# A two-layer macaron block on one core: the expert layer's small tables turned and copied inside the main block

## The chip, the cores and the metric

The kernel runs on one core of one Trainium2 chip. The metric is the device time of one execution in microseconds (us), from launch to end. Engines are named as in the profile: PE is TensorE, PEld its weight loads, DVE is VectorE, ACT is ScalarE, POOL is GpSimd, SP is SyncE, which here only starts DMA transfers.

## The reference

Four layers follow each other on `x` (8 batches of 512 rows of 256 numbers). Only the first, the expert layer with its attention, is touched:

```python
x = x + 0.5 * ffn(_layernorm(x), gate_w, gate_b, rms_w, w1, b1, w2, b2)   # 8 experts, all of them computed
x = x + attn(_layernorm(x), Wq, bq, Wk, bk, Wv, bv)
x = x + 0.5 * ffn(_layernorm(x), ...)                                     # the same weights again
x = x + 0.5 * routed(_layernorm(x), ...); x = x + latent_attn(_layernorm(x), ...); x = x + 0.5 * routed(...)

def ffn(x, ...):
    logits = x @ gate_w.T + gate_b                       # 8 gates
    norm_g = ...                                         # one factor per row, from the largest gate
    h = gelu(einsum('nd,edh->neh', x, w1) + b1)          # 8 x 512 hidden values
    y = einsum('neh,ehd->ned', h, w2) + b2
    return (y * norm_g[:, None, None]).sum(axis=1)
```

Since the experts are summed with one factor per row, `b2` enters only as its sum over the experts.

## The kernel before, in words

`expert_and_head_layers` walks through 16 stages: each batch passes the expert part twice, with the attention of a batch between its passes, spread over DVE. A stage holds the 512 rows of one batch, turned so that features lie on partitions, as two half-precision parts `y_hi` and `y_lo`. It runs over 32 slices of 128 hidden values (`ht` 0 to 31, four of them one expert). For a slice PE does `up` (6 matmuls into `hid`), ACT applies gelu twice (`g_full`, `g_hi`, with the bias column `b1_col`), POOL makes the rest `g_lo`, and PE does `down` (6 matmuls into `acc`). PE's order is written out by hand: up 0, 1, 2, then for each `ht` up `ht`+3 and down `ht`. `up` waits for gelu of three slices back, `down` for `g_lo` of its own slice.

In stage 0 the weights are loaded as well. They come in chunks of 512 KB (an expert's `w1`, then its `w2`) through four staging slots. For a chunk ACT makes the upper half-precision part (`split_chunk_head`, L232), DVE the lower one (`split_chunk_tail`, L242). Chunks 0 and 1 are split ahead of stage 0, chunks 2 and 3 right after the first slice's gelu, and `up` of slice 4 waits for both of their tails. SP loads chunk 4 into a slot when the tail of chunk 0 is done, and so on; the other seven batches of `x` (L845) are queued on SP ahead of chunk 6.

Before all this stands a setup block of its own. POOL starts nine small loads (L282 to L290; the last is the rotary table `rope`), SP the load of batch 0 and four chunks (L275, L223). PE waits for all nine small loads, then turns `b1_rows` (L309), sums `b2_rows` by a matmul with `ones` (L312) and turns `gate_rows` (L316) into the PSUM tile `small`; DVE copies the results into `b1_col`, `b2_sum` and, in two parts, `gate_hi` and `gate_lo` (L296 to L303). A block ends when all engines have come to its end, and only then does the next one begin.

The main block then begins with batch 0. DVE waits for the rows (`x_first`), takes their statistics (L74), works out mean and inverse deviation in 17 small dependent steps and `shift` (L699), and then the tails of chunks 0 and 1. ACT splits the heads of chunks 0 and 1, then applies the norm (`y`, L705). PE turns `y` into `turn` (8 transposes, L144), DVE splits it into `y_hi` and `y_lo` (`split_turned`, L602 and L605), and stage 0 begins on PE with `up` of slice 0 (L150 to L152). Each engine executes its own instructions in the order in which they are written. A function table of ACT is loaded by an instruction of its own, which the compiler puts in.

Of the kernel before, what the change touches and what calls it, by code (L numbers as in the profile page):

```python
# [7 lines left out]
F32 = mybir.dt.float32  # L8
# [146 lines left out]
def expert_and_head_layers(nc, keep, x, ident, io):  # L155
# [8 lines left out]
    with ExitStack() as ctx:  # L164
# [85 lines left out]
            return [2 * e, 2 * e + 1] if e < EXPERTS else list(range(2 * EXPERTS, len(chunks)))  # L250


        with ExitStack() as setup:
            def tmp(name, shape, dt=F32):
                return setup.enter_context(nc.sbuf_tensor(name, shape, dt))

            def tsem(name):
                return keep.enter_context(nc.semaphore(name))

            b1_rows = tmp("b1_rows", [HID_TILES, P])  # L260
            gate_rows = tmp("gate_rows", [EXPERTS, D])
            b2_rows = tmp("b2_rows", [EXPERTS, D])
            ones = tmp("ones", [EXPERTS, 1])
            gate_t = tmp("gate_t", [P, KD, EXPERTS])
            small = setup.enter_context(nc.psum_tensor("small", [P, 3, 512], F32))
            small_in = keep.software(nc.semaphore("small_in"))
            small_t = tsem("small_t")
            ones_set = tsem("ones_set")
            gate_step = tsem("gate_split_step")

            SMALL_LOADS = 8
            with nc.Block() as block:
                @block.sync
                def _(sp):
                    sp.dma_start(x[:, 0], io["x"][0].rearrange("(t p) d -> p t d", p=P)).then_inc(x_first, 16)  # L275
                    for c in range(SLOTS):
                        load_chunk(sp, c)

                @block.gpsimd
                def _(pool):  # L280
                    pool.memset(ones[:, :], 1.0).then_inc(ones_set, 1)
                    pool.dma_start(b1_rows[:, :], io["b1"].rearrange("e (j p) -> (e j) p", p=P)).then_inc(small_in, 16)  # L282
                    pool.dma_start(gate_rows[:, :], io["gate_w"]).then_inc(small_in, 16)
                    pool.dma_start(b2_rows[:, :], io["b2"]).then_inc(small_in, 16)
                    pool.dma_start(gate_bias[:, :], io["gate_b"].rearrange("(e o) -> e o", o=1)).then_inc(small_in, 16)
                    pool.dma_start(rms_w[:, :], io["rms_w"].partition_broadcast(P)).then_inc(small_in, 16)
                    for i, name in enumerate(("bq", "bk", "bv")):
                        pool.dma_start(qkv_bias[:, i * D:(i + 1) * D],
                                       io[name].partition_broadcast(P)).then_inc(small_in, 16)
                    pool.dma_start(rope[:, :, :, :],  # L290
                                   io["rope_tab"].rearrange("(t p) c i -> p t c i", p=P)).then_inc(small_in, 16)

                @block.vector
                def _(dve):
                    dve.wait_ge(small_t, 3)
                    dve.tensor_copy(b1_col[:, :], small[:, 0, 0:HID_TILES])  # L296
                    dve.tensor_copy(b2_sum[:, :], small[:, 1, 0:KD])
                    dve.tensor_scalar(gate_t[:, :, :], small[:, 2, 0:KD * EXPERTS].rearrange("p (k e) -> p k e", k=KD),
                                      WS, None, ALU.mult).then_inc(gate_step, 1)
                    dve.wait_ge(gate_step, 1)  # L300
                    dve.tensor_copy(gate_hi[:, :, :], gate_t[:, :, :]).then_inc(gate_step, 1)
                    dve.wait_ge(gate_step, 2)
                    dve.tensor_tensor(gate_lo[:, :, :], gate_t[:, :, :], gate_hi[:, :, :], ALU.subtract)  # L303

                @block.tensor
                def _(pe):
                    pe.wait_ge(small_in, 16 * (SMALL_LOADS + 1))
                    pe.wait_ge(ones_set, 1)
                    pe.transpose(small[:, 0, 0:HID_TILES], b1_rows[:, :],  # L309
                                 ident[0:HID_TILES, 0:HID_TILES]).then_inc(small_t, 1)  # L310
                    for k in range(KD):
                        last = pe.matmul(small[:, 1, k:k + 1], b2_rows[:, k * P:(k + 1) * P], ones[:, :],  # L312
                                         start=True, stop=True)
                    last.then_inc(small_t, 1)
                    for k in range(KD):
                        last = pe.transpose(small[:, 2, k * EXPERTS:(k + 1) * EXPERTS],  # L316
                                            gate_rows[:, k * P:(k + 1) * P], ident[0:EXPERTS, 0:EXPERTS])
                    last.then_inc(small_t, 1)


        GBUF = 4
        AHEAD = 3
# [454 lines left out]
        def act_stage(act, n):  # L777
# [3 lines left out]
            for ht in range(HID_TILES):  # L781
# [30 lines left out]
                if ht == NEXT_AT + LAG + 1 and not last_stage:  # L812
                    act.wait_ge(y_turned, n + 2)
                    for k in range(KD):
                        act.activation(y_hi[:, 1 - odd, k, :], turn[:, k, :], ACT.Copy).then_inc(y_split, 1)

        with nc.Block() as block:
            @block.tensor
            def _(pe):
                pe.wait_ge(normed, TILES)  # L820
                transpose_tiles(pe, y, turn, ident[:, :]).then_inc(y_turned, 1)
                freed = (y_split, 4)
                for n in range(STAGES):
                    if n == 1:
                        pe.wait_ge(chunk_tail, len(chunks))
                    freed = pe_stage(pe, n, freed)
                turn_acc(pe, STAGES)

            @block.vector
# [1484 lines left out]
```

## Time and profile before

| | us |
|---|---|
| median of 3 runs | 2927.89 (2927.53 to 2929.93) |
| the profiled execution, whole | 2929.78 |
| its span, first to last instruction | 2928.0 |
| busy in the span: PE | 2487.5 (85%) |
| DVE | 2105.5 (72%) |
| ACT | 1570.2 (54%) |
| POOL | 843.4 (29%) |

The profiled execution lies 1.89 us above the median, near the slowest of the three, and 1.78 us of it lie outside the span. All engines have much idle time on average, but not in the same stretches: the expert layer takes the first 1585 us or so, and PE is nearly always busy there.

### The profile page before, as it was taken

The numbers are of one execution on the slowest core, as the hardware profiler recorded it, in microseconds if no ns is written. First come the engines' busy times: TensorE is split into PE (matmuls) and PEld (weight loads), VectorE is DVE, ScalarE is ACT, GpSimd is POOL, SyncE is SP. The second block draws the span as 40 slices with busy tenths as digits, with TensorE's granted clock in tenths as the row PEclk, the third lists the DMA queues.
The fourth block names the chain that finished last, engine by engine and source line by source line (L and its number), as shares of the span: only waits on it lengthen the run. The fifth ranks groups of instructions, "written<-read, shape, count | busy, mean of one in ns | idle before, by whom it ended". The sixth has DMA issues, their size and how long they took to land. (4 is left out here: it accounts for less than half of the span.)

```text
span 2928.0 us, 39722 instructions
## 1 busy us (share of the span) xinstructions
PE 2487.5 (85%) x14369; PEld 1353.9 (46%) x14369; DVE 2105.5 (72%) x3904; ACT 1570.2 (54%) x2517; POOL 843.4 (29%) x816
## 2 busy tenths in 40 slices
PE   6999999999999999989995567588888888897276
PEld 3444444444444444444442355255555555564164
DVE  3479688878979896888512754589778878974754
ACT  5655454645555554546553251277667766765241
POOL 3444343444444443435442100002112211212000
PEclk9999999999999999999998766699999999998577
DMA  5000000000000000000001001000000000000101
GB/s 165 26 1 1 1 1 1 1 1 1 1 1 1 1 1 1 1 1 1 1 1 49 15 1 37 0 2 2 2 2 2 2 3 2 2 2 2 49 16 58
DMA packets 29477, 33.24 MB, mean 11 GB/s; under 512 B 6568, under 2 KB 25704, under 8 KB 29272
## 3 DMA queue, kind: packets, MB, share of 16 engines
q1 hardware_dynamic: 28296, 28.02, 3.0%
q0 software_dynamic: 976, 2.56, 0.3%
q8 instruction: 120, 1.97, 0.3%
q14 instruction: 85, 0.70, 0.1%
HBM read 25.72 MB, written 4.19 MB: 10 GB/s over the span
## 5 line engine op out<-in xcount | busy, mean ns | idle before, releaser
L716 POOL TENSOR_TENSOR g_lo<-g_full,g_hi 128x512 f16<-128x512 f32 x512 | 658.7, 1290 | 910.3 <-ACT g_hi L788 908.6
L788 ACT ACTIVATE g_full<-hid,b_col 128x512 f32<-128x512 f32 x512 | 351.6, 687 | 559.5 <-PE hid L152 558.1
L150 PE MATMUL hid<-y_hi,w_hi 128*128 128x512 f16 x1024 | 396.1, 387 | 37.6 <-DVE y_lo L774 34.9
L151 PE MATMUL hid<-y_lo,w_hi 128*128 128x512 f16 x1024 | 395.3, 386 | 0.0
L152 PE MATMUL hid<-y_hi,w_lo 128*128 128x512 f16 x1024 | 394.8, 386 | 0.0
L150 PE MATMUL acc<-g_hi,w_hi 128*128 128x512 f16 x1024 | 388.9, 380 | 0.0
L151 PE MATMUL acc<-g_lo,w_hi 128*128 128x512 f16 x1024 | 388.9, 380 | 0.0
L152 PE MATMUL acc<-g_hi,w_lo 128*128 128x512 f16 x1024 | 388.6, 379 | 0.0
L788 ACT ACTIVATE g_hi<-hid,b_col 128x512 f16<-128x512 f32 x512 | 349.0, 682 | 0.0
L2048 DVE TENSOR_REDUCE mla_m_col<-mla_ps 128x1 f32<-128x512 f32 (+3 forms) x512 | 224.9, 483 | 62.4 <-PE mla_ps L1890 56.6
L2151 ACT ACTIVATE mla_p_full<-mla_ps 128x1280 f32<-128x1280 f32 x128 | 158.4, 1237 | 140.0 <-PE mla_ps L1920 139.6
L2129 DVE TENSOR_TENSOR mla_p_lo<-mla_p_full,mla_p_hi 128x1280 f16<-128x1280 f32 x128 | 205.4, 1605 | 2.9 <-ACT mla_p_hi L2151 2.4
L2188 POOL TENSOR_TENSOR mla_o_lo<-mla_o,mla_o_hi 128x512 f16<-128x512 f32 x64 | 106.5, 1670 | 324.8 <-ACT mla_o_hi L2160 324.8
L1889 PE MATMUL mla_ps<-mla_key_hl,mla_q_hi 128*128 128x512 f16 (+3 forms) x512 | 130.4, 308 | 70.5 <-DVE mla_m_col L2048 69.7
L677 DVE TENSOR_TENSOR prod<-score,v_rows 128x1024 f32<-128x1024 f32 x128 | 178.5, 1394 | 3.0
L150 PEld LDWEIGHTS hid<-y_hi,w_hi 128*128 128x128 f16 x1024 | 101.5, 99 | 161.7 <-DVE y_lo L774 38.8
L640 DVE TENSOR_TENSOR prod<-qk_rot 128x1024 f32<-128x1024 f32 x128 | 173.2, 1353 | 3.3
L1916 PE MATMUL mla_ps<-mla_q_hi,mla_key_hl 128*128 128x512 f16 (+3 forms) x512 | 156.6, 306 | 8.2 <-issue 6.7
L152 PEld LDWEIGHTS hid<-y_hi,w_lo 128*128 128x128 f16 x1024 | 101.8, 99 | 125.6 <-issue 8.6
L679 DVE TENSOR_REDUCE o_rows<-prod 128x64 f32<-128x1024 f32 x128 | 156.1, 1220 | 4.4
L643 DVE TENSOR_REDUCE score<-prod 128x64 f32<-128x1024 f32 x128 | 156.1, 1220 | 4.4
L2151 ACT ACTIVATE mla_p_hi<-mla_ps 128x1280 f16<-128x1280 f32 x128 | 157.6, 1231 | 0.0
(366 smaller groups left out, 4823.8 us busy)
## 6 DMA issues: line engine op xcount, KB each, us to landing
stage<-in_L_ffn_w_dram SPq DMA_DIRECT2D x16, 512.0 KB, 4.8
x<-in_L_attn_x_dram SPq DMA_DIRECT2D x8, 512.0 KB, 8.4
routed_w<-in_L_ffn_w_dram SPq DMA_DIRECT2D x4, 1024.0 KB, 8.2
out_dram<-x SPq DMA_DIRECT2D x8, 512.0 KB, 4.5
mla_sums<-mla_sum_row SPq DMA_DIRECT2D x128, 2.0 KB
mla_wq<-in_L_attn_Wq_dram SPq DMA_DIRECT2D x1, 1024.0 KB, 7.3
mla_wout<-in_L_attn_Wout_dram SPq DMA_DIRECT2D x1, 1024.0 KB, 8.6
routed_wqkv<-in_L_ffn_wq_dram SPq DMA_DIRECT2D x2, 256.0 KB, 3.7
```

Of the source, the lines that this page charges most:

```text
L150: pe.matmul(out, w_hi, v_hi, start=first, stop=False)
L151: pe.matmul(out, w_hi, v_lo, start=False, stop=False)
L152: return pe.matmul(out, w_lo, v_hi, start=False, stop=final)
L640: dve.tensor_tensor(pr, q4, k4, ALU.mult).then_inc(head_step, 1)
L643: dve.tensor_reduce(score[:, row:row + GROUP, :], pr, AX.X, ALU.add).then_inc(head_step, 1)
L677: dve.tensor_tensor(pr, e4, v4, ALU.mult).then_inc(head_step, 1)
L716: pool.tensor_tensor(g_lo[:, g, :], g_full[:, g, :], g_hi[:, g, :], ALU.subtract).then_inc(tail_done, 1)
L788: act.activation(out[:, g, :], hid[:, ht % 4, :], ACT.Gelu, bias=b1_col[:, ht:ht + 1], scale=1.0 / WS).then_inc(gelu_done, 1)
L1916: pe.matmul(flat[:, at:at + cols], key_hl[:, (slot + (h + 1) // H) % 2, toks], q_hi[:, hh % RING, t * P:], start=True, stop=False)
L2048: dve.tensor_reduce(m_col[:, g % 2, t, j:j + 1], flat[:, QUERY_AT[t]:QUERY_AT[t] + (t + 1) * P], AX.X, ALU.max).then_inc(s_max, 1)
L2129: dve.tensor_tensor(p_lo[:, hh % 2, :], p_full[:, hh % 2, :], p_hi[:, hh % 2, :], ALU.subtract).then_inc(p_tail, 1)
L2151: act.activation(out[:, hh % 2, :], flat[:, 3 * 512:3 * 512 + KEY_COLS], ACT.Exp, scale=float(MLA_DIM) ** -0.5).then_inc(exp_done, 1)
```

## The change

The setup block is gone. Its loads, turns and copies become three functions that are called inside the main block: `small_loads` first on POOL, `small_turns` first on PE, `small_copies` on DVE between the norm of batch 0 and the tails of chunks 0 and 1. SP starts batch 0 and the first four chunks at its beginning of the main block, in the order of before. The turned tables go to the first bank of `acc` in place of a PSUM tile of their own, and PE waits for the copies (`small_out`) before stage 0, as does ACT. The five source tiles keep their place in the on-chip memory for the whole layer, so the tiles behind them move up.

```diff
-        with ExitStack() as setup:
-            with nc.Block() as block:            # setup block: small loads, turns, copies
...
+        small = acc[:, 0, :]
+        def small_loads(pool):
+            pool.memset(ones[:, :], 1.0).then_inc(ones_set, 1)
+            pool.dma_start(b1_rows[:, :], ...).then_inc(small_in, 16)
...
+            pool.dma_start(rope[:, :, :, :], ...).then_inc(small_in, 16)
+        def small_turns(pe):
+            pe.wait_ge(small_in, 16 * SMALL_LOADS)
+            pe.wait_ge(ones_set, 1)
+            pe.transpose(small[:, 0:HID_TILES], b1_rows[:, :], ident[0:HID_TILES, 0:HID_TILES])
...
+            last.then_inc(small_t, 1)
+        def small_copies(dve):
+            dve.wait_ge(small_t, 1)
+            dve.tensor_copy(b1_col[:, :], small[:, 0:HID_TILES]).then_inc(small_out, 1)
...
+            dve.tensor_tensor(gate_lo[:, :, :], gate_t[:, :, :], gate_hi[:, :, :], ALU.subtract).then_inc(small_out, 1)
             @block.tensor
             def _(pe):
+                small_turns(pe)
                 pe.wait_ge(normed, TILES)
                 transpose_tiles(pe, y, turn, ident[:, :]).then_inc(y_turned, 1)
+                pe.wait_ge(small_out, SMALL_STEPS)
             @block.vector
                 for part in range(LN_PARTS):
                     normalise(dve, 0, 0, part)
+                small_copies(dve)
                 for c in range(2):
                     split_chunk_tail(dve, c)
             @block.sync
+                sp.dma_start(x[:, 0], io["x"][0].rearrange("(t p) d -> p t d", p=P)).then_inc(x_first, 16)
+                for c in range(SLOTS):
+                    load_chunk(sp, c)
             @block.gpsimd
+                small_loads(pool)
             @block.scalar
                 for c in range(2):
                     split_chunk_head(act, c)
                 apply_norm(act, 0, 0)
+                act.wait_ge(small_out, SMALL_STEPS)
```

How DVE's instructions stand. First the program's start, as a difference (- before, + after; `small` is the PSUM tile of the tables, `stats` and `ln_col` belong to the norm):

```order
-L293 UNCONDITIONAL_BRANCH
-L296 COPY b_col<-small 128x32
-L297 COPY b_sum<-small 128x2
-L298 TENSOR_SCALAR gate_t<-small 128x16
-L301 CAST gate_hi<-gate_t 128x16
-L303 TENSOR_TENSOR gate_lo<-gate_t,gate_hi 128x16
-L272 UNCONDITIONAL_BRANCH
-L829 UNCONDITIONAL_BRANCH
+L812 UNCONDITIONAL_BRANCH
 L74 BN_STATS stats<-x 128x6 x4
 L81 TENSOR_TENSOR ln_col<-stats 128x4
```

The five copies and the end of a block (L272) stood ahead of the statistics of batch 0; nothing but the branch into the main block does now. Then, on DVE again, the end of the norm (`w_lo` is a chunk's tail, `y_hi` the first part of the turned batch):

```order
 L61 SCALAR_TENSOR_TENSOR rstd<-newton,rstd 128x4
-L699 SCALAR_TENSOR_TENSOR shift<-ln_col,rstd 128x4
+L642 SCALAR_TENSOR_TENSOR shift<-ln_col,rstd 128x4
+L787 COPY b_col<-acc 128x32
+L788 COPY b_sum<-acc 128x2
+L789 TENSOR_SCALAR gate_t<-acc 128x16
+L792 CAST gate_hi<-gate_t 128x16
+L794 TENSOR_TENSOR gate_lo<-gate_t,gate_hi 128x16
 L242 SCALAR_TENSOR_TENSOR w_lo<-stage,w_hi 128x2x512
 L242 SCALAR_TENSOR_TENSOR w_lo<-stage,w_hi 128x1024
```

The copies now stand between `shift` and the two tails, with `split_turned` behind those.

How ACT's instructions stand at its way into stage 0, with the semaphores each waits for. Before:

```order
L232 ACTIVATE w_hi<-stage 128x1024 [waits slot_in1]
L705 ACTIVATE y<-x,shift,rstd 128x256 [waits norm_step]
L705 ACTIVATE y<-x,shift,rstd 128x256 x3
L788 ACT_TABLE_LOAD
L788 ACTIVATE g_full<-hid,b_col 128x512 [waits up_done]
L788 ACTIVATE g_hi<-hid,b_col 128x512
```

After:

```order
L232 ACTIVATE w_hi<-stage 128x1024 [waits slot_in1]
L648 ACTIVATE y<-x,shift,rstd 128x256 [waits norm_step]
L648 ACTIVATE y<-x,shift,rstd 128x256 x3
L731 ACT_TABLE_LOAD [waits up_done]
L731 ACTIVATE g_full<-hid,b_col 128x512 [waits small_out]
L731 ACTIVATE g_hi<-hid,b_col 128x512
```

The first gelu now has two waits, and the compiler has put the gelu table's load between them: the load stands behind the wait for `up` of slice 0 (`up_done`), where it had no wait before.

## Rows read from the trace of the kernel before

**Rows 1.** Page, part 2: busy tenths of PE in 40 slices of 73.2 us.

```profile
PE   6999999999999999989995567588888888897276
```

**Rows 2.** Waits of PE, 27:110, then 27:1600: us in total, times, longest.

```profile
PE hid L150 <- DVE y_lo L605: 2.7, 1, 2.7
...
PE hid L150 <- DVE y_lo L774: 34.9, 8, 6.4
```

**Rows 3.** Timeline 0:28: start, us, engine, line, operation; in brackets idle, releaser.

```profile
1.80 0.45 SPq L275 DMA_DIRECT2D x<-in_L_attn_x_dram  x1
2.31 2.06 SPq L223 DMA_DIRECT2D stage<-in_L_ffn_w_dram  x4
6.79 0.78 POOL L290 DMA_DIRECT2D rope<-in_rope_tab_dram  x1
13.07 0.31 PE L309 MATMUL small<-ident,b_rows 32*128 32x32 f32 x1 [13.07 <-DMA rope<-in_rope_tab_dram]
14.05 0.36 PE L316 MATMUL small<-ident,gate_rows 8*128 8x8 f32 x2
15.03 0.17 DVE L303 TENSOR_TENSOR gate_lo<-gate_t,gate_hi 128x16 f16<-128x16 f32 x1
15.50 1.41 DVE L74 BATCH_NORM_STATS2 stats<-x 128x6 f32<-128x256 f32 x4 [0.30 <-PEq L272]
20.10 2.35 DVE L242 SCALAR_TENSOR_TENSOR w_lo<-stage,w_hi 128x1024 f16<-128x1024 f32 x2
20.21 2.08 ACT L705 ACTIVATE y<-x,shift,rstd 128x256 f32<-128x256 f32 x4 [1.45 <-DVE shift L699]
22.31 1.28 ACT L788 ACT_TABLE_LOAD   x1
22.34 1.97 PE L144 MATMUL turn<-ident,y 128*128 128x128 f32 x8 [7.93 <-ACT y L705]
25.68 1.29 DVE L605 TENSOR_TENSOR y_lo<-turn,y_hi 128x512 f16<-128x512 f32 x2
27.02 0.61 PE L150 MATMUL hid<-y_hi,w_hi 128*128 128x512 f16 x1 [2.71 <-DVE y_lo L605]
```

**Rows 4.** DMA issues: number, KB each, median us to landing (last: whole span).

```profile
x<-in_L_attn_x_dram SPq DMA_DIRECT2D x1, 512.0 KB, 4.1
...
stage<-in_L_ffn_w_dram SPq DMA_DIRECT2D x4, 512.0 KB, 6.7
...
rope<-in_rope_tab_dram POOLq DMA_DIRECT2D x1, 32.0 KB, 6.2
...
x<-in_L_attn_x_dram SPq DMA_DIRECT2D x8, 512.0 KB, 8.4
```

**Rows 5.** Timeline 29:37, the first slices of stage 0.

```profile
29.80 0.69 ACT L788 ACTIVATE g_full<-hid,b_col 128x512 f32<-128x512 f32 x1 [6.21 <-PE hid L152]
...
30.95 2.00 ACT L232 ACTIVATE w_hi<-stage 128x1024 f16<-128x1024 f32 x2
...
31.15 1.15 POOL L716 TENSOR_TENSOR g_lo<-g_full,g_hi 128x512 f16<-128x512 f32 x1 [23.57 <-ACT g_hi L788]
...
32.04 2.48 DVE L242 SCALAR_TENSOR_TENSOR w_lo<-stage,w_hi 128x1024 f16<-128x1024 f32 x2 [5.08 <-ACT w_hi L232]
...
34.99 0.38 PE L150 MATMUL acc<-g_hi,w_hi 128*128 128x512 f16 x1
...
36.28 0.38 PE L150 MATMUL hid<-y_hi,w_hi 128*128 128x512 f16 x1
```

**Rows 6.** Timeline of ACT, 58:63: a change of function table in stage 0.

```profile
59.14 1.28 ACT L797 ACT_TABLE_LOAD   x1
60.43 0.23 ACT L797 ACTIVATE logit<-logit 128x32 f32<-128x32 f32 x1
```

**Rows 7.** Timeline 50:52: a POOL subtraction and a small DVE step beside it.

```profile
51.43 1.16 POOL L716 TENSOR_TENSOR g_lo<-g_full,g_hi 128x512 f16<-128x512 f32 x1 [1.88 <-ACT g_hi L788]
51.44 1.17 DVE L61 SCALAR_TENSOR_TENSOR gate_c<-gate_c 128x4 f32<-128x4 f32 x1
```

**Rows 8.** Busy by stretch: us, PE, PEld, DVE, ACT, POOL, granted clock, DMA, GB/s.

```profile
309.10:315.90 6.80, 4.73 (x12) 1.70 (x13) 4.36 (x5) 1.27 (x2) 0.61 (x1) 0.50 0.00 0
```

More of the change, by code:

```diff
@@ L250, in chunks_at @@
             return [2 * e, 2 * e + 1] if e < EXPERTS else list(range(2 * EXPERTS, len(chunks)))
-        with ExitStack() as setup:
[L254 to L271, printed above, removed]
-            with nc.Block() as block:
[L273 to L318, printed above, removed]
@@ L321, in expert_and_head_layers @@
+        b1_rows = sb("b1_rows", [HID_TILES, P])
+        gate_rows = sb("gate_rows", [EXPERTS, D])
+        b2_rows = sb("b2_rows", [EXPERTS, D])
+        ones = sb("ones", [EXPERTS, 1])
+        gate_t = sb("gate_t", [P, KD, EXPERTS])
+        small_in = keep.software(nc.semaphore("small_in"))
+        small_t = sem("small_t")
+        small_out = sem("small_out")
+        ones_set = sem("ones_set")
+        SMALL_LOADS = 9
         GBUF = 4
@@ L815, in act_stage @@
                         act.activation(y_hi[:, 1 - odd, k, :], turn[:, k, :], ACT.Copy).then_inc(y_split, 1)
+        small = acc[:, 0, :]
+        def small_loads(pool):
+            pool.memset(ones[:, :], 1.0).then_inc(ones_set, 1)
+            pool.dma_start(b1_rows[:, :], io["b1"].rearrange("e (j p) -> (e j) p", p=P)).then_inc(small_in, 16)
+            pool.dma_start(gate_rows[:, :], io["gate_w"]).then_inc(small_in, 16)
+            pool.dma_start(b2_rows[:, :], io["b2"]).then_inc(small_in, 16)
+            pool.dma_start(gate_bias[:, :], io["gate_b"].rearrange("(e o) -> e o", o=1)).then_inc(small_in, 16)
+            pool.dma_start(rms_w[:, :], io["rms_w"].partition_broadcast(P)).then_inc(small_in, 16)
+            for i, name in enumerate(("bq", "bk", "bv")):
+                pool.dma_start(qkv_bias[:, i * D:(i + 1) * D], io[name].partition_broadcast(P)).then_inc(small_in, 16)
+            pool.dma_start(rope[:, :, :, :],
+                           io["rope_tab"].rearrange("(t p) c i -> p t c i", p=P)).then_inc(small_in, 16)
@@ new lines, in small_turns @@
+        def small_turns(pe):
+            pe.wait_ge(small_in, 16 * SMALL_LOADS)
+            pe.wait_ge(ones_set, 1)
+            pe.transpose(small[:, 0:HID_TILES], b1_rows[:, :], ident[0:HID_TILES, 0:HID_TILES])
+            for k in range(KD):
+                pe.matmul(small[:, 64 + k:65 + k], b2_rows[:, k * P:(k + 1) * P], ones[:, :], start=True, stop=True)
+            for k in range(KD):
+                last = pe.transpose(small[:, 128 + k * EXPERTS:128 + (k + 1) * EXPERTS],
+                                    gate_rows[:, k * P:(k + 1) * P], ident[0:EXPERTS, 0:EXPERTS])
+            last.then_inc(small_t, 1)
@@ new lines, in small_copies @@
+        def small_copies(dve):
+            dve.wait_ge(small_t, 1)
+            dve.tensor_copy(b1_col[:, :], small[:, 0:HID_TILES]).then_inc(small_out, 1)
+            dve.tensor_copy(b2_sum[:, :], small[:, 64:64 + KD]).then_inc(small_out, 1)
+            dve.tensor_scalar(gate_t[:, :, :], small[:, 128:128 + KD * EXPERTS].rearrange("p (k e) -> p k e", k=KD),
+                              WS, None, ALU.mult).then_inc(small_out, 1)
+            dve.wait_ge(small_out, 3)
+            dve.tensor_copy(gate_hi[:, :, :], gate_t[:, :, :]).then_inc(small_out, 1)
+            dve.wait_ge(small_out, 4)
+            dve.tensor_tensor(gate_lo[:, :, :], gate_t[:, :, :], gate_hi[:, :, :], ALU.subtract).then_inc(small_out, 1)
@@ L817, in expert_and_head_layers @@
+        SMALL_STEPS = 5
         with nc.Block() as block:
```

## The prediction

> **What bounds the kernel now.** I read the page's slices first: PE is busy nine tenths or more in nearly every slice of the first half [rows 1]. So in the expert layer time is saved only where PE itself starts earlier or waits less. The waits of PE tell where: from 27 to 110 us there is one wait in all, the one that ends at 27.02 [rows 2]. Once stage 0 has begun, PE runs through it without another stop, so whatever brings its first matmul forward moves all of stage 0, and what hangs on it later hangs on semaphores of the same core. The start of the kernel is a pure latency chain, and the question is how long this chain is.
>
> The timeline shows the chain [rows 3]. Nine small loads are on their way until `rope` lands at 13.07 (6.79 + 6.2 [rows 4]). PE's small turns end at 14.05 + 0.36 = 14.41, DVE's copies at 15.03 + 0.17 = 15.20, and the block ends. The statistics of batch 0 begin at 15.50, though its rows were asked for at 1.80 and landed 4.1 us later, at 5.9 [rows 3, 4]. From there the norm runs in a row: statistics and small steps to 20.21, ACT's four applications to 22.29, PE's turns to 24.31, DVE's split to 26.97, first `up` at 27.02.
>
> **The change part by part.** (1) *The norm of batch 0 leaves the chain.* It can begin at 5.9. Its DVE part takes 20.21 - 15.50 = 4.71 us, so `shift` is there at 10.6. ACT stands ahead of that with the two chunk heads, 1.0 us each (2.00 for two [rows 5]). The four chunks are issued between 2.31 and 4.37 and land 6.7 us later in the median, so the second is there by about 9.7 and split by 10.7; its first table load, which is as long as the others (1.28 [rows 3]), is over long before. ACT applies the norm from 10.7 to 12.8. That is 1.6 us ahead of PE, which is in the small turns until 14.41. The whole norm is hidden, with this much to spare.
>
> (2) *The small tables stay, in the same place in time.* POOL and SP start the same loads in the same order; only the block in which they stand has another name. `rope` landing at 13.07 now is the start of the chain. PE: 14.41 - 13.07 = 1.34. The eight turns of `y` follow on PE, 1.97, to 16.38.
>
> (3) *DVE's row behind the copies sets the end.* The copies end 0.79 after PE, at 15.20. Behind the copies' wait for `small_t` two tails are queued that could have run earlier, and nothing but DVE's order holds them: 2.35, to 17.6 with a few hundredths between. That is later than PE's 16.38, so PE's turns cost nothing (they have 1.2 us of cover). Then `split_turned`: from the end of the turns to the first `up` were 27.02 - 24.31 = 2.71. First `up`: 17.6 + 2.71 = 20.31. The added wait of PE for `small_out` ended at 15.20 and costs nothing.
>
> (4) *The sum so far*: 27.02 - 20.31 = 6.71 us earlier.
>
> (5) *The gelu table's load moves behind a wait.* Before, it ran at 22.31 while PE still turned `y` [rows 3]. Now ACT comes to it when `up` of slice 0 is done, so the first gelu is 1.28 later against PE. Who waits for that? From the first `up` on, the times were: gelu of slice 0 begins at +2.78 (29.80), its `g_lo` ends at +5.28 (32.30), the tails of chunks 2 and 3 end at +7.50 (34.52); PE wants that `g_lo` for `down` 0 at +7.97 (34.99) and those tails for `up` 4 at +9.26 (36.28) [rows 5]. With 1.28 more the first is there at +6.56 and the second at +8.78. The slack left is 1.41 and 0.48. So I take nothing for it; the ends are 0 and, if the slack is gone altogether, 1.28.
>
> What the trace shows of such a load is 1.28, and the next instruction begins 0.01 after it [rows 6]. The Trainium skill ("ScalarE: Activation LUTs", What ACT_TABLE_LOAD costs) counts about 1.38 us of draining on top of 1.28 for each change of table, 2.66 in all. By that rule the tails would come at +10.16, `up` 4 would wait 0.90, and the sum would be 6.71 - 0.90 = 5.81; the rows show no such drain, so I keep 1.28.
>
> (6) *Loads behind it.* SP may load chunk 4 when the tail of chunk 0 is done, now at about 16.4 in place of 21.3, 4.9 earlier while PE is 6.71 earlier; the seven loads of `x` and chunks 6 and 7 are queued behind. They lose 1.8 against PE. In stage 0 no wait of PE for a tail shows at all [rows 2], and the loads took 4 to 8 us each [rows 4] for a chunk that is wanted one or two experts (some 10 us each) later. I take nothing.
>
> (7) *PE's clock at the start.* From the first `up` to `down` 0 24 matmuls took 7.97 us; six of the same size then took 36.28 - 34.99 = 1.29 [rows 5], so 24 would take 5.16. The first slices ran slowly, at the lower of the clock's two levels (1.2 GHz), after a start in which PE had little to do. After the change PE has also idled just before (from 16.38 to 20.31), so I take the same slow start. If it were shorter the gain would grow, by 2.81 at the utmost, less what the chunk tails allow (below).
>
> **The sum.** The profiled execution took 2929.78, so after the change it would take 2923.07. It lies 1.89 above the median, and I take the gain off the median: 2927.89 - 6.71 = 2921.2.
>
> **The rivals.**
>
> *More: the clock rises sooner.* With PE at 2.4 GHz from the first `up`, the first gelu is wanted at +1.5, and `up` 4 at 5.16 + 1.29 = +6.45. Its tails then come at 1.5 + 1.28 (table) + 1.15 (gelu, 29.80 to 30.95) + 2.00 (heads) + 1.57 (32.95 to 34.52) = +7.5, and PE waits 1.05. The extra gain is 2.81 - 1.05 = 1.8: 2919.4. For it speaks that PE's turns and small turns now follow each other; against it, the idle time before the first `up` has become longer (3.9 for 2.7 us).
>
> *The last small load lands later.* DVE now works while POOL still starts transfers (until 6.79 + 0.78 = 7.57). That the two can hold each other up is seen later: a DVE step that takes 0.16 elsewhere takes 1.17 beside a POOL subtraction [rows 7]. If the statistics (1.41) held POOL's last starts up for their whole length, `rope` would land 1.41 later, and there is no cover for that: 2922.6. The Trainium skill ("SBUF — State Buffer", Who interferes with whom) says that a DVE instruction with at most one input in SBUF, outside the two-port modes, does not contend with GpSimd; for the statistics, which read `x` alone, this rival's price would by that rule be zero.
>
> *The norm does not get off the chain.* The 4.1 us for the rows of batch 0 are one number; the median over all eight loads of `x` is 8.4 [rows 4]. If the four chunks behind it slowed it to that, the rows would land at 10.2, `y` be ready at 17.0, the turns at 19.0, and `up` would begin at 21.7: a gain of 5.3, 2922.5. Up to about 8.7 a later landing would cost nothing. Against it: the queue is the same as before, and there the rows came after 4.1.
>
> *Slower: PE's clock later on.* In the expert layer PE stops eight times for `y_lo` (34.9 us in all [rows 2]), and a stretch at half clock can follow, as the one of 6.80 us with 0.50 granted [rows 8]. These stretches don't belong to the instructions but to when the clock falls and rises, and the change moves all of them by 6.71. A stretch that is longer by half of 6.80 costs half of that, 1.70. Four of the eight would eat the gain, all eight (13.6) give 2934.8. Against it: the three runs of the kernel before, in which these moments must have varied too, lie within 2.4 us. Milder forms, one or two stretches more, give 2923 to 2925.
>
> **How the numbers follow.** The forecast, 2920.0 to 2922.4 by the spread of the runs, gets 0.64. The sooner clock 0.10, the later `rope` 0.08 (with the table's longer price), the late rows 0.05, one or two slow stretches more 0.08, the slower case 0.05, of which hardly more than half is beyond the bound. The range runs from the sooner clock, less half the spread, to one or two slow stretches: 2918.4 to 2925.0. The bound of what a measurement here can tell is 0.2%, 5.86 us, which is 2922.03: the forecast lies only 0.8 beyond it, so about 0.53 of its 0.64 and the sooner clock count as faster, 0.63; slower by over 0.2% 0.04; the rest, 0.33, is within.
>
> **What would show it.** Statistics at about 5.9; PE's small turns still released by `rope` at about 13.1; `y` ready before 14.4; first `up` at 20.3 with `split_turned` running straight behind the tails; a table load between `up` of slice 0 and the first gelu, and no wait of PE in stage 0. The last instruction of the expert layer 6 to 7 us earlier. The prediction is wrong if `rope` lands at another time than 13.1, if PE waits for tails or `g_lo` in the first slices, or if the gain seen at 30 us is not there at 1585.

## The result, and the profile after

| | before | changed |
|---|---|---|
| median of 22 runs each | 2929.11 (2925.61 to 2935.35) | 2924.72 (2918.44 to 2928.43) |
| profiled execution, whole | 2929.78 | 2925.51 |
| its span | 2928.0 | 2923.7 |
| first `up` of stage 0 | 27.02 | 19.95 |
| first `down` of stage 0 | 34.99 | 27.54 |
| start of the last stretch behind the expert layer | 1590.56 | 1584.81 |

The changed kernel takes 0.9983 of the time of before, with an interval of 0.9977 to 0.9990: 4.98 us less, between 2.9 and 6.7. The interval lies below 1, so the gain is clear of noise, and the time lies inside the forecast's range. But it is 3.5 us above the forecast of 2921.2, and the gain of 0.17% lies within the bound of 0.2%, on the other side of it from the forecast. The ratios of this document leave out the one execution in a slow state, of the kernel e4 below: 2999.38 us at a granted clock of 0.868, beside 0.924 or 0.925 in its others.

The head of the changed kernel, from its timeline (start, us, engine, line, operation; in brackets the idle time before and its releaser; `shift` L642, `small` is now `acc`, and L548 is `split_turned` of batch 0):

```profile
5.83 1.41 DVE L74 BATCH_NORM_STATS2 stats<-x 128x6 f32<-128x256 f32 x4 [5.83 <-DMA x<-in_L_attn_x_dram]
...
6.79 0.78 POOL L771 DMA_DIRECT2D rope<-in_rope_tab_dram  x1
...
10.55 2.07 ACT L648 ACTIVATE y<-x,shift,rstd 128x256 f32<-128x256 f32 x4 [0.54 <-DVE shift L642]
...
12.93 0.31 PE L777 MATMUL acc<-ident,b_rows 32*128 32x32 f32 x1 [12.93 <-DMA rope<-in_rope_tab_dram]
...
14.19 1.97 PE L144 MATMUL turn<-ident,y 128*128 128x128 f32 x8
...
14.88 0.17 DVE L794 TENSOR_TENSOR gate_lo<-gate_t,gate_hi 128x16 f16<-128x16 f32 x1
...
14.97 2.35 DVE L242 SCALAR_TENSOR_TENSOR w_lo<-stage,w_hi 128x1024 f16<-128x1024 f32 x2
...
18.56 1.29 DVE L548 TENSOR_TENSOR y_lo<-turn,y_hi 128x512 f16<-128x512 f32 x2
...
19.95 0.58 PE L150 MATMUL hid<-y_hi,w_hi 128*128 128x512 f16 x1 [3.79 <-DVE y_lo L548]
...
22.75 1.28 ACT L731 ACT_TABLE_LOAD   x1 [10.13 <-PE hid L152]
...
24.05 0.69 ACT L731 ACTIVATE g_full<-hid,b_col 128x512 f32<-128x512 f32 x1
...
26.29 2.48 DVE L242 SCALAR_TENSOR_TENSOR w_lo<-stage,w_hi 128x1024 f16<-128x1024 f32 x2 [6.44 <-ACT w_hi L232]
...
27.54 0.38 PE L150 MATMUL acc<-g_hi,w_hi 128*128 128x512 f16 x1
...
28.83 0.39 PE L150 MATMUL hid<-y_hi,w_hi 128*128 128x512 f16 x1
```

This answers to [rows 3] and [rows 5]. The statistics begin as soon as the rows land, at 5.83 in place of 15.50, and `y` is made from 10.55 to 12.62. `rope` lands at 12.93, the turns of `y` follow the small turns directly at 14.19, the copies end at 15.05, the tails run from 14.97 to 17.32 as a group, and `split_turned` ends at 19.85. The first `up` begins at 19.95, 7.07 earlier than before. The statistics took 1.41 and POOL's start of `rope` 0.78, as in [rows 3], though they now lie beside each other's work; the Trainium skill ("SBUF — State Buffer", Who interferes with whom) says that such a DVE instruction does not contend with GpSimd, and for these two operations the trace agrees.

The table load is where the order showed it: at 22.75, released by the end of `up` 0. It takes 1.28 and the gelu starts at 24.05, 0.02 after its end. The drain of about 1.38 that the Trainium skill ("ScalarE: Activation LUTs", What ACT_TABLE_LOAD costs) adds is not in these rows. The tails of chunks 2 and 3 end at 26.29 + 2.48 = 28.77, and `up` 4 begins at 28.83: the slack is 0.06.

Waits of PE in the changed kernel, over 20:110 and over 20:1600 (total, times, longest):

```profile
PE hid L150 <- DVE y_lo L548: 3.8, 1, 3.8
...
PE hid L150 <- DVE y_lo L717: 34.9, 8, 6.4
```

They answer to [rows 2]: the one wait ahead of stage 0, then none to 110 us, and the same eight waits for `y_lo`, 34.9 us in total, 6.4 at the longest. The change has neither removed nor made a wait behind the head. The page's slices of PE, to be read beside [rows 1]:

```profile
PE   7999998999999999999995577588888888897276
```

The first slice has gained; no other place stands out. So the 7.07 us have to be followed in time. The next rows are timeline rows of PE, first of before: two matmuls at the start of the same stage, and the first matmul behind the expert layer.

```profile
409.84 0.61 PE L150 MATMUL hid<-y_hi,w_hi 128*128 128x512 f16 x1 [3.72 <-DVE y_lo L774]
...
414.94 0.40 PE L150 MATMUL hid<-y_hi,w_hi 128*128 128x512 f16 x1
...
1590.56 0.28 PE L1052 MATMUL routed_ps<-ident,routed_pos_rows_f 16*128 16x16 f32 x1 [8.91 <-DVE routed_pos_rows_f L979]
```

The same three of the changed kernel:

```profile
402.20 0.39 PE L150 MATMUL hid<-y_hi,w_hi 128*128 128x512 f16 x1 [3.72 <-DVE y_lo L717]
...
404.80 0.38 PE L150 MATMUL hid<-y_hi,w_hi 128*128 128x512 f16 x1
...
1584.81 0.28 PE L1041 MATMUL routed_ps<-ident,routed_pos_rows_f 16*128 16x16 f32 x1 [8.88 <-DVE routed_pos_rows_f L968]
```

PE has waited 3.72 for `y_lo` in both. But before, the stretch from the first of these rows to the second took 5.10 us, at 0.61 for the first matmul; after, it took 2.60, at 0.39. The lead grows from 7.64 to 10.14 in this one place. By the end of the expert layer it is 1590.56 - 1584.81 = 5.75, so it has been lost again elsewhere. Busy time by stretch (us, PE, PEld, DVE, ACT, POOL, granted clock, DMA share, GB/s) of before shows the clock in two such places, and in a part of the latent attention layer near the end:

```profile
400.00:420.00 20.00, 16.28 (x69) 7.21 (x68) 14.41 (x16) 11.46 (x18) 5.96 (x6) 0.83 0.00 0
...
1195.00:1220.00 25.00, 21.29 (x108) 10.46 (x107) 21.80 (x25) 17.08 (x27) 9.35 (x7) 1.00 0.00 1
...
2300.00:2650.00 350.00, 305.27 (x2350) 198.03 (x2350) 292.54 (x498) 244.42 (x307) 66.59 (x85) 0.99 0.01 2
```

The same stretches of the changed kernel:

```profile
400.00:420.00 20.00, 17.80 (x86) 8.27 (x87) 16.97 (x18) 12.41 (x18) 10.30 (x7) 1.00 0.00 0
...
1195.00:1220.00 25.00, 21.28 (x89) 9.15 (x88) 19.09 (x21) 13.79 (x20) 7.17 (x7) 0.86 0.00 0
...
2300.00:2650.00 350.00, 304.43 (x2346) 197.43 (x2344) 292.42 (x496) 245.47 (x310) 68.93 (x82) 0.99 0.01 2
```

In 400:420 the clock was 0.83 before and is 1.00 after; in 1195:1220 it was 1.00 and is 0.86. Half-clock stretches (0.50, 1.2 GHz, as in [rows 8]) follow the waits of PE, but not after each wait in each execution.

### The profile page after: what moved, and what is told of

It is laid out like the page before. It is cut to its first block and busy times, and to the rows that moved or that the text cites. A ratio compares the mean times of both kernels' runs of the same rounds, so it can differ in the third digit from the quotient of the medians.

```text
span 2923.7 us, 39712 instructions
## 1 busy us (share of the span) xinstructions
PE 2495.6 (85%) x14369; PEld 1358.1 (46%) x14369; DVE 2104.3 (72%) x3904; ACT 1570.2 (54%) x2517; POOL 846.1 (29%) x816
## 3 DMA queue, kind: packets, MB, share of 16 engines
q8 instruction: 120, 1.97, 0.3%
## 5 line engine op out<-in xcount | busy, mean ns | idle before, releaser
L150 PE MATMUL hid<-y_hi,w_hi 128*128 128x512 f16 x1024 | 398.2, 389 | 38.7 <-DVE y_lo L717 34.9
L622 DVE TENSOR_REDUCE o_rows<-prod 128x64 f32<-128x1024 f32 x128 | 156.2, 1220 | 4.4
L586 DVE TENSOR_REDUCE score<-prod 128x64 f32<-128x1024 f32 x128 | 156.1, 1220 | 4.4
```

The source lines that it names most:

```text
L150: pe.matmul(out, w_hi, v_hi, start=first, stop=False)
L622: dve.tensor_reduce(o_rows[:, t, g * GROUP * HEAD_DIM:(g + 1) * GROUP * HEAD_DIM].rearrange("p (i d) -> p i d", d=HEAD_DIM), pr, AX.X, ALU ...
```

## The experiments

All were timed in five rounds beside the kernel before. "Gain" is what the ratio makes of a time of 2929 us. First `up` and `down`, the expert layer's end (the row behind it, as above) and the span are those of the profiled execution, in us.

| kernel | median | ratio, interval | gain | up | down | expert end | span |
|---|---|---|---|---|---|---|---|
| before | | | | 27.02 | 34.99 | 1590.56 | 2928.0 |
| e1_after | 2924.20 | 0.9982 [0.9973, 0.9990] | 5.3 | 19.90 | 27.76 | 1583.20 | 2918.2 |
| e2_copies_first | 2930.45 | 0.9998 [0.9990, 1.0007] | 0.6 | 27.12 | 34.60 | 1592.74 | 2930.6 |
| e3_tails_first | 2923.08 | 0.9976 [0.9967, 0.9986] | 7.0 | 19.21 | 25.98 | 1583.86 | 2921.3 |
| e4_own_semaphore | 2920.07 | 0.9966 [0.9953, 0.9978] | 10.0 | 17.86 | 24.92 | 1582.87 | 2918.0 |
| e5_no_act_wait | 2921.62 | 0.9976 [0.9966, 0.9986] | 7.0 | 20.39 | 28.20 | 1583.53 | 2918.6 |
| e6_before_filled | 2926.53 | 0.9988 [0.9979, 0.9997] | 3.5 | 27.02 | 34.99 | 1578.71 | 2924.5 |
| e7_after_filled | 2922.47 | 0.9970 [0.9959, 0.9980] | 8.8 | 20.75 | 27.93 | 1574.17 | 2920.0 |
| e8_own_nowait_filled | 2917.48 | 0.9961 [0.9947, 0.9975] | 11.4 | 17.37 | 24.30 | 1571.31 | 2913.8 |
| e9_own_nowait | 2918.05 | 0.9962 [0.9949, 0.9975] | 11.1 | 17.93 | 24.77 | 1582.37 | 2914.2 |
| e10_warm_head | 2916.84 | 0.9959 [0.9946, 0.9972] | 12.0 | 21.51 | 26.69 | 1582.16 | 2917.2 |
| e11_warm_filled | 2917.10 | 0.9959 [0.9947, 0.9970] | 12.0 | 21.07 | 26.25 | 1573.88 | 2918.6 |
| e12_warm_head_half | 2917.00 | 0.9954 [0.9940, 0.9968] | 13.5 | 16.96 | 22.14 | 1579.55 | 2914.6 |

**What made the gain, and how it is passed on.** The first theory: the head's lead of 7 us is real, comes from the norm's new place alone, and is passed on. The rival: some of it is lost in a fixed way behind the head. First the changed kernel itself, once more.

> The changed kernel once more, beside the three variants on the same chip. Theory (the lead of the first up is passed on whole; stretches of half clock later in the expert layer move it up and down by chance): first up at 19.95 again within 0.2, so 7.1 us before that of the kernel before; the lead at the end of the expert layer anything from 4 to 10; time 4 to 8 us below the kernel before. Rival (the lead is lost in a fixed way downstream, because later stages wait for DVE): the lead at the end of the expert layer is 5.7 again and the half-clock stretches stand at the same places as in the first profile of the changed kernel.

It gave 5.3 us again, and its first `up` stood at 19.90. But its profiled execution reached the end of the expert layer 7.36 ahead of before, and the end of the span 9.8 ahead, where the first profile of the same program had 5.75 and 4.3. A difference of 5.5 us between two executions of one program is as large as the gain in question; no single pair of traces can tell where a part of it went.

Next, the copies put ahead of the norm on DVE, all else as changed:

```diff
+                small_copies(dve)
                 dve.wait_ge(x_first, 16)
                 for part in range(LN_PARTS):
                     normalise(dve, 0, 0, part)
-                small_copies(dve)
```

> On DVE the five copies stand ahead of the norm of batch 0 again, all else as in the changed kernel (so the block's end is still gone, the chunk heads are still early). Theory (the norm's place in DVE's row is the gain): copies end at 15.05, norm 4.7 to 19.8, y 2.1 to 21.9, turns 2.0 to 23.8, split 2.7: first up at 26.5, gain 0.5 us, time same as the kernel before within 3 us. Rival (the block's end and the early chunk heads are what pays): first up at 21 or earlier, gain over 5 us.

Timeline of e2:

```profile
15.48 0.17 DVE L794 TENSOR_TENSOR gate_lo<-gate_t,gate_hi 128x16 f16<-128x16 f32 x1
...
15.57 1.40 DVE L74 BATCH_NORM_STATS2 stats<-x 128x6 f32<-128x256 f32 x4
...
20.28 2.07 ACT L648 ACTIVATE y<-x,shift,rstd 128x256 f32<-128x256 f32 x4 [9.73 <-DVE shift L642]
...
27.12 0.59 PE L150 MATMUL hid<-y_hi,w_hi 128*128 128x512 f16 x1 [2.75 <-issue]
```

The statistics stand behind the copies' end (15.48 + 0.17) as they did behind the block's end, `y` begins at 20.28, the first `up` at 27.12, and the gain is 0.6 with an interval around zero. So the whole gain hangs on the norm's place on DVE: with one block less and the chunk heads early, but the norm behind the copies, no gain shows.

Now the other order, the tails ahead of the copies:

```diff
+                for c in range(2):
+                    split_chunk_tail(dve, c)
                 small_copies(dve)
-                for c in range(2):
-                    split_chunk_tail(dve, c)
```

> The tails of chunks 0 and 1 stand ahead of the copies on DVE. Theory (behind the copies' wait the tails set the first up): tails run 10.6 to 12.9, copies 14.3 to 15.1, PE's turns end at 16.16 and the split of 2.7 starts there: first up at 18.9, 1.1 us earlier than in the changed kernel. Rival (PE's own turns or the table of gelu set it): no earlier than 19.95. In time 1 us is below what shows.

Timeline of e3:

```profile
11.02 2.35 DVE L242 SCALAR_TENSOR_TENSOR w_lo<-stage,w_hi 128x1024 f16<-128x1024 f32 x2
...
19.21 0.58 PE L150 MATMUL hid<-y_hi,w_hi 128*128 128x512 f16 x1 [2.75 <-issue]
...
25.55 2.48 DVE L242 SCALAR_TENSOR_TENSOR w_lo<-stage,w_hi 128x1024 f16<-128x1024 f32 x2 [6.44 <-ACT w_hi L232]
...
28.09 0.39 PE L150 MATMUL hid<-y_hi,w_hi 128*128 128x512 f16 x1 [0.65 <-DVE w_lo L242]
```

The first `up` came at 19.21, though `rope` had landed at 13.22, 0.29 later than in the changed kernel. That shows that DVE's row behind the copies did set the end there. It also shows the cover of the table load used up: here PE's clock rose early (first `up` to first `down` 6.77 in place of 7.59), and `up` 4 waited 0.65 for the tail that the later gelu had pushed back. Of the other kernels with the late load, e4 and e7 wait 0.37 and 0.24 there, and the changed kernel, e1 and e2 don't; of those without it (e5, e8 to e12) none waits.

**The two prices that are left in the head.** In the changed kernel PE's small turns wait for all nine small loads, of which they use three. e4 gives the other six a semaphore of their own, which DVE waits for behind `split_turned` and ACT at its first use of the logits:

```diff
-        SMALL_LOADS = 9
+        rest_in = keep.software(nc.semaphore("rest_in"))
+        SMALL_LOADS, REST_LOADS = 3, 6
...
+                dve.wait_ge(rest_in, 16 * REST_LOADS)
```

> PE waits for its own three small loads only; the other six have a semaphore of their own, waited for by DVE after the first split and by ACT before the first gate logits. Theory (the last small load starts the chain): the third load lands at about 9.1, small turns end at 10.5, copies run behind shift to 11.3, tails to 13.7; y is ready at 12.6 and the turns end at 14.6, so the split ends and the first up starts at 17.3, 2.7 us earlier than in the changed kernel, 9.7 before that of the kernel before. Rival (lost in a fixed way downstream): the same first up, but the lead at the end of the expert layer no larger than in the changed kernel run beside it.

Timeline of e4:

```profile
9.33 0.31 PE L781 MATMUL acc<-ident,b_rows 32*128 32x32 f32 x1 [9.33 <-DMA b_rows<-in_L_ffn_b_dram]
...
11.57 2.35 DVE L242 SCALAR_TENSOR_TENSOR w_lo<-stage,w_hi 128x1024 f16<-128x1024 f32 x2
...
13.14 1.97 PE L144 MATMUL turn<-ident,y 128*128 128x128 f32 x8 [2.48 <-ACT y L651]
...
17.86 0.59 PE L150 MATMUL hid<-y_hi,w_hi 128*128 128x512 f16 x1 [2.75 <-issue]
```

PE's small turns begin at 9.33, the tails at 11.57 behind the norm, and the turns of `y` wait only for `y`. The first `up` is at 17.86, and the gain 10.0. What sets the start now is `x` and its norm; the rows of batch 0 landed at 6.31 here, 0.48 later than in the changed kernel, which is most of the 0.56 by which the start missed the 17.3.

e5 takes ACT's wait for the copies away (PE's own wait for them, ahead of `up` 0, already orders the first gelu behind them):

```diff
                 apply_norm(act, 0, 0)
-                act.wait_ge(small_out, SMALL_STEPS)
```

> The changed kernel without ACT's wait for the copies ahead of stage 0 (the order is kept by PE, which waits for the copies before the up that ACT waits for), so the compiler puts the gelu table's load back ahead of the wait for up 0. Theory (the load behind the wait has just enough cover in the changed kernel): the first gelu starts 1.28 us earlier against the first up, no wait of PE for the tails of chunks 2 and 3 even if the clock rises early, first up at 19.95 as in the changed kernel, time the same within 1 us. Rival (the load behind the wait costs its whole length): 1.3 us less than the changed kernel.

Timeline of e5:

```profile
20.39 0.59 PE L150 MATMUL hid<-y_hi,w_hi 128*128 128x512 f16 x1 [3.79 <-DVE y_lo L548]
...
23.14 0.69 ACT L731 ACTIVATE g_full<-hid,b_col 128x512 f32<-128x512 f32 x1 [8.60 <-PE hid L152]
```

With one wait left in front of the first gelu its table load goes back ahead of that wait: the gelu begins 2.75 after the first `up`, where the changed kernel needs 24.05 - 19.95 = 4.10, 1.35 more. The first `up` itself is 0.44 later, as `rope` landed at 13.36. The gain of 7.0 lies above the changed kernel's 5.0, but the intervals overlap, so what the later table load cost the end is not settled to better than some 2 us. Both edits together:

> The changed kernel with the three small loads on a semaphore of their own and without ACT's wait ahead of stage 0; no idle matmuls. Theory (the lead of the first up is passed on whole): first up at 17.3 to 17.9, lead 9.1 to 9.7, no wait of PE for tails in the first slices even if the clock rises early, time 9 to 10 us below the kernel before, within 3. Rival (in the kernels with idle matmuls it was these, not the early start, that paid): 5 us below at most.

Timeline of e9:

```profile
13.18 1.28 ACT L735 ACT_TABLE_LOAD   x1
...
17.93 0.58 PE L150 MATMUL hid<-y_hi,w_hi 128*128 128x512 f16 x1 [2.75 <-issue]
...
20.69 0.69 ACT L735 ACTIVATE g_full<-hid,b_col 128x512 f32<-128x512 f32 x1 [6.23 <-PE hid L152]
```

The table load is at 13.18, off every path, PE has no wait in stage 0, and the gain is 11.1, somewhat above the 9 to 10 of the theory and far from the rival's 5.

Put the unfilled kernels together (all but e6, e7, e8 and e11). Their leads at the first `down` over 34.99 are 7.45 for the changed kernel, and for e1, e2, e3, e4, e5, e9, e10 and e12 7.23, 0.39, 9.01, 10.07, 6.79, 10.22, 8.30 and 12.85: 72.3 in total. Their gains are 4.98, 5.3, 0.6, 7.0, 10.0, 7.0, 11.1, 12.0 and 13.5: 71.5. So over the nine the two sums agree, while a single kernel's gain lies between 2.5 below its lead and 3.7 above it.

The lead is not handed on untouched, though. By the table the same nine traces are 59.9 ahead in total at the end of the expert layer, 12.4 less than at the first `down`, and 75.6 at the end of the span. e1, e5 and e10 keep their lead through the layer within 0.3; the other six lose 1.7 to 2.6 there. Five of these six (e2, e3, e4, e9, e12) have a half-clock stretch in 255:280 that the other four and the kernel before don't have, behind a wait of 2.2 that all ten have. Busy time by stretch of e9, columns as above:

```profile
255.00:280.00 25.00, 22.79 (x102) 10.33 (x101) 24.14 (x40) 12.34 (x22) 9.91 (x8) 0.93 0.00 1
```

The same stretch of e10, which is e9 with more work for PE in the head:

```profile
255.00:280.00 25.00, 22.79 (x110) 10.69 (x109) 24.14 (x42) 13.05 (x22) 11.41 (x9) 1.00 0.00 1
```

The granted clock is 0.93 in e9, as in the other four, and 1.00 in e10. So there is no loss that every kernel pays, and the rival of a fixed loss behind the head falls; what comes and goes are steps of a few us. Why the changed kernel itself shows about 5 in both of its measurements and not 7 is not settled: the first interval ends at 6.7, short of the 7.07 at the first `up`, the second at 7.9.

**PE's clock behind the head.** e6 is the kernel before with matmuls of no use in the waits at the start of seven stages, 14 to 28 each, into a tile that the next `up` overwrites; e7 the changed kernel with the same.

```diff
+        FILL = {3: 26, 4: 15, 6: 28, 9: 20, 11: 26, 12: 15, 14: 14}
...
+                if ht == 0 and n in FILL:
+                    pe.wait_ge(gelu_done, 2 * (n * HID_TILES - 3))
+                    for _ in range(FILL[n]):
+                        pe.matmul(hid[:, 0, :], w1_hi[:, 0, 0:P], w1_hi[:, 0, 0:SEQ], start=True, stop=True)
```

> The kernel before, with idle matmuls (14 to 28, into the PSUM bank that the next up overwrites) ahead of PE's wait at the start of the seven stages where PE waits 3.5 to 6.4 us for the split batch. Theory (stretches at half clock after these waits are what moves the lead about): no half-clock stretch at these seven places, so 3 to 10 us less than the kernel before; the ones at other waits (around 457, 784, 879, 1254 us) stay. Rival (the lead is lost by a fixed chain through DVE): time as the kernel before, within 2 us.

> The changed kernel with the same idle matmuls in the same seven places. Theory (the lead is passed on whole, chance at those waits is gone): first up 7.1 earlier than in the kernel before with idle matmuls, lead at the end of the expert layer 7.1 within 2, time 7 us below it within 2. Rival (part of the lead is always lost): lead at the end of the expert layer 6 or less, time 5 us below it or less.

Busy time by stretch of e6, columns as above:

```profile
400.00:420.00 20.00, 19.52 (x95) 9.03 (x93) 16.94 (x20) 12.39 (x19) 8.14 (x6) 1.00 0.00 1
...
1195.00:1220.00 25.00, 24.52 (x120) 11.15 (x118) 21.77 (x25) 14.93 (x22) 11.69 (x8) 1.00 0.00 1
...
2300.00:2650.00 350.00, 303.39 (x2301) 195.95 (x2302) 288.00 (x487) 240.24 (x305) 65.80 (x74) 0.97 0.01 2
```

With PE kept at work the clock is 1.00 in both places, and the expert layer ends at 1578.71, 11.9 us sooner than before. In this pair of executions the half-clock stretches behind the seven waits cost that much, and such stretches are what moves the lead about. But the gain at the end is only 3.5. The last row says where the rest went: in 2300:2650, long behind any of these matmuls, the clock is 0.97, where before and the changed kernel have 0.99. The matmul that starts at 2300.14 before starts at 2288.72 in e6, the one of 2650.34 at 2646.74: the lead falls from 11.4 to 3.6 in this stretch. The other filled kernels show 0.97, 0.97 and 0.98 there, the unfilled ones 0.99, but for e2 with 0.98, which is also set back by 4 us there. That the time is lost in this stretch, and that the clock is lower in it, is shown; 0.02 of 350 us is 7 us, but the shares are rounded to 0.01, so whether the clock is all of the 7.8 is not shown, and why filling in the first layer should lower it in the last is open.

e7 was to tell whether the lead passes whole once the stretches are gone. It did not come out clean: the lead over e6 was 6.27 at the first `up`, 4.54 at the end of the expert layer and 4.1 by the medians, below the 7 expected and as the rival had it (6 or less, 5 or less). One half-clock stretch more near 267 us is in its trace (granted clock 0.89 in 260:275, 1.00 around the same wait in e6), so the filling had not taken away all that it was meant to; whether that alone is the loss is not shown.

e8 is e9 with the filling:

> The changed kernel with the three small loads on a semaphore of their own, without ACT's wait, and with the idle matmuls: the parts that helped, together. Theory: first up at 17.3 to 17.9, no wait of PE in stage 0 after it, lead over the filled kernel before 9 to 10 us, time 2 to 3 us below the filled changed kernel, 13 to 19 below the kernel before. Rival (the lead is capped downstream): time as the filled changed kernel.

It reached the end of the expert layer at 1571.31, 11.1 ahead of e9, and ended with the same gain, 11.4 for 11.1. Against e6 it is 9.1 us ahead by the medians, as the theory had it; the 13 to 19 against the kernel before were missed, since the filling's part was given back again.

**PE's clock in the head.** The last three kernels are e9 (for e10 and e12) and e8 (for e11) with matmuls of no use on `ident`, into a tile that is overwritten, ahead of PE's small turns, ahead of the turns of `y` and behind them (in e10 36, 16 and 16):

```diff
+                idle(pe, 36)
                 small_turns(pe)
+                idle(pe, 16)
                 pe.wait_ge(normed, TILES)
                 transpose_tiles(pe, y, turn, ident[:, :]).then_inc(y_turned, 1)
+                idle(pe, 16)
```

> As e9_own_nowait, and PE does idle matmuls on the identity ahead of the small turns, between these and the turns of the batch, and between those and the first up. Theory (the slow first slices come from PE's clock after a start with little work): turns of the batch in 1.0 in place of 1.97, first up at 16.4 to 16.9, the 24 matmuls to the first down in 5.2 to 5.5 in place of 7 to 8 and no wait of PE for the tails; 3 to 4 us more lead than e9_own_nowait at the first down, time 2 to 4 us below it. Rival (the first slices are slow for another reason, such as loads on their way): 24 matmuls in 7 or more, time as e9_own_nowait or above.

Timeline of e10:

```profile
1.84 10.89 PE L804 MATMUL hid<-ident 128*128 128x128 f32 x72 [1.84 <-PEq L2252]
...
12.65 0.25 PE L781 MATMUL acc<-ident,b_rows 32*128 32x32 f32 x1
...
21.51 0.38 PE L150 MATMUL hid<-y_hi,w_hi 128*128 128x512 f16 x1
...
26.69 0.38 PE L150 MATMUL acc<-g_hi,w_hi 128*128 128x512 f16 x1
```

36 written matmuls in single precision stand as 72 in the trace and take 10.89 us, so PE came late to its small turns (12.65) and the first `up` was at 21.51. Yet the first `down` was there after 5.18 us, where e9 took 6.84 and the kernel before 7.97; the prediction had worked out 5.16 for full clock. The loads on their way don't explain that: the DMA share is 1.04 in 21:27 here and 0.99 in 26:33 before. The views by stretch read a granted clock of 1.00 in both, but the trace's record of the clock begins only later in the kernel before: its first entry, full clock, is at 32.68 before, 24.86 in the changed kernel and 7.31 in e10. There the starts of like matmuls come to lie half as far apart (0.43 and 0.22 us before, 0.21 and 0.11 for those on `ident` in e10). So the slow first slices are the clock. As for the time, the first `down` came 1.9 later than in e9 and not 3 to 4 earlier, and the gain, 12.0 for 11.1, can't be told apart from e9's.

> As e10_warm_head, with the idle matmuls at the seven stage starts as well. Theory: first down as in e10_warm_head, expert layer 10 to 12 us shorter from the first up on than without them, of which the latent layer gave back 5 to 8 in the three kernels with idle matmuls; time 3 to 6 us below e10_warm_head. Rival (the giving back was chance): 10 us below it.

e11 was to end 3 to 6 us below e10. It led by 8.3 at the end of the expert layer, and its time was the same: the filling's gain was given back once more. With half the matmuls (18, 8 and 8) and no filling:

> As e10_warm_head with half the idle matmuls, since each counted twice there and they held PE up: the small turns began at 12.65 and the first up at 21.5. Theory (clock): small turns at 9.3 to 9.6 again, turns of the batch in 1.0, first up at 16.4 to 17.0, first down 5.2 after it, at 21.6 to 22.2, so 13 us ahead of the kernel before at that place; time 12 to 13 us below it, within 3. Rival (the first slices can't be had faster without a wait for tails): first up as said, first down 6 or more after it.

Timeline of e12:

```profile
13.12 1.09 PE L144 MATMUL turn<-ident,y 128*128 128x128 f32 x8 [1.11 <-ACT y L651]
...
16.96 0.38 PE L150 MATMUL hid<-y_hi,w_hi 128*128 128x512 f16 x1 [0.96 <-issue]
...
22.14 0.38 PE L150 MATMUL acc<-g_hi,w_hi 128*128 128x512 f16 x1
```

The turns of `y` take 1.09 for 1.97, the first `up` is at 16.96 with 0.38 for a matmul, the first `down` 5.18 later. The ratio of 0.9954 [0.9940, 0.9968], some 13.5 us, is the lowest of all, and its interval lies below that of the changed kernel. Against e9, e10 and e11 the intervals don't tell it apart.

## Why the prediction was right, and where it missed

**The norm leaves the chain (1): right.** `y` was ready at 12.62 (forecast 12.8), and e2 shows that the gain hangs on this.

**The small tables stay in time (2): right**, with 12.93 for 13.07. In the other kernels that kept this change's order of loads and waits (e1, e2, e3, e5, e7) `rope` landed between 12.87 and 13.72, so some 0.8 us of scatter belong to this number.

**DVE's row sets the end (3): right.** First `up` at 19.95 for 20.31. Of the 0.36 that it came sooner, 0.14 are `rope`'s landing. e3 confirms the reason.

**The sum (4): 6.71 forecast, 7.07 measured** at the first `up`, 7.45 at the first `down`.

**The table load (5): its place and length right, its cover too large.** 1.28 and no drain, as forecast. The slack of `up` 4 was 0.06 and not 0.48, and in e3, where the clock rose sooner, it was gone and PE waited 0.65. The 5.81 with the drain of the Trainium skill ("ScalarE: Activation LUTs", What ACT_TABLE_LOAD costs) would have been close to the measured gain of 4.98, but not for its reason: no such drain is in the rows.

**The loads behind it (6) and the slow start (7): right.** No wait of PE for a tail in stage 0; the first `up` to the first `down` took 7.59 for 7.97.

**What failed is the last step, "I take the gain off the median", with the spread that was laid around it.** It hands 6.71 on whole. The head won 7.07, but the medians lie 4.39 apart, and the interval of 2.9 to 6.7 does not hold 7.07, so by this measurement some of the lead did not reach the end. Two terms in this step were mis-sized. The base of 2927.89, the median of three runs, is 1.2 below the median of 22. And the three runs' scatter of 2.4 us was used twice: for the forecast's own range of 2920.0 to 2922.4, and as the argument against the rival of the clock ("the three runs of the kernel before, in which these moments must have varied too, lie within 2.4 us"). Twenty-two runs of the same kernel lie 9.7 us apart, those of the changed one 10.0. That rival's mechanism, half-clock stretches behind the waits for `y_lo` that the change shifts about, is what the traces show: 2.5 us won in 400:420, and a clock of 0.86 for 1.00 in 1195:1220. It deserved more than the 0.13 it got, and in both directions, and with it the chance of more than 0.2%, which stood on a margin of 0.8 us, should have been near even. Where the 2.3 us between 6.71 and 4.39 went in the 22 runs stays open. They are less than two runs of one kernel can lie apart, but 6.71 lies at the very edge of the interval. In the first profile of the changed kernel 1.7 of the 7.45 at the first `down` were gone by the end of the expert layer, in its second one none, and a loss that every kernel pays is not behind it, as e1, e5 and e10 show.

The rivals: the first 24 matmuls of the changed kernel show the clock risen only a little sooner (7.59 for 7.97, where the rival wanted 5.16), `rope` was not held up, and the rows of batch 0 landed in time. The mild form of the clock's rival, 2923 to 2925, holds the measured time.

## What to carry to other kernels

A dependent chain at the start can be read from one timeline to a few tenths of a us, and over nine kernels what was taken from it adds up to what arrived at the end; but in each of them steps of some 2 us come and go behind it. So a gain of 0.2% has to be held against the scatter of many runs, and three runs show a quarter of it. When an engine's order is rewritten, ask at each place what already stands ready behind a wait: here one semaphore for nine loads held the first matmul back by another 2 us (19.90 in e1, 17.86 in e4), and a wait that was not needed put a table load between the first slice and its gelu. A gain in one stage of a kernel is not a gain at the end: time the whole with and without it.

## What the runs showed of the hardware that had not been expected

- Half-clock stretches behind waits of 6.4 us at the most: in the same place of the same code, after the same wait of 3.72, one execution ran at 0.61 us for a matmul and the other at 0.39. Filling seven of these waits took about 12 us off the expert layer's 1560 in one pair of traces.
- Taking them away with matmuls of no use gained 8 to 12 us there, and in e6 7.8 of them were given back far behind, in 2300:2650, where the granted clock is lower (0.97 for 0.99).
- A second wait ahead of an ACT instruction decides where the compiler puts its table load: at 13.18 in e9, at 22.75 behind `up` in the changed kernel.
- A single-precision matmul of 128 by 128 is recorded as two (36 written in e10 stand as 72), a transpose of the same size as one (the 8 of `y` stand as 8). The records on `ident` start 0.21 us apart until 7.30 and 0.11 from there on.
- The record of the granted clock begins only when the clock first rises (32.68 before, 24.86 changed), and the views read 1.00 ahead of it, though the matmuls there run at half that pace.
